# Latents in one pass over eight token groups, layer-norm statistics by ones-matrix products, in a transformer layer on eight cores

### What is the reference?

```python
h = layernorm(x)                                  # no weight, eps 1e-5
cq = rms_norm(h @ w_qa.T, q_a_ln_w)               # 2048 -> 1536, eps 1e-6
ckv = h @ w_kva.T                                 # 2048 -> 512 + 64
k_pe = rope(ckv[..., 512:])                       # one for all heads
ckv_l = rms_norm(ckv[..., :512], kv_a_ln_w)
q = cq @ w_qb.T; kv = ckv_l @ w_kvb.T             # 16 heads
x = x + causal_attention(q, k, v) @ w_o.T
h = layernorm(x)
x = x + fwht(silu(h @ W1.T) * (h @ W3.T)) @ W2.T  # 2048 -> 8192 -> 2048
```

### What does the change do?

Both passes become one loop over the eight groups, in the order `GO`; groups 0 to 3 are the core's own and get sixteen latent tiles (four for keys and values, twelve for queries), the others four. The input is loaded once, with two buffers, from a layout in which each partition's part of a group lies in one piece; the token-major loads, `bn_stats`, the transposes and the two barriers are gone. The sum of squares of the input is a sum over sixteen products of a ones matrix with squares that VectorE writes to a ring of three slots; the mean comes from 64 columns of 1/2048 that stand behind the 64 rotary columns of `wkva_b`; the sum of squares of each latent tile goes through the same ring, one tile behind. The mean is taken out by one product with `raw`. The rsqrt of the layer norm is not applied to the latents: it cancels against the rms norm but for the epsilon, which `tsum_ve` carries. ScalarE copies the latent tiles out of PSUM, and, in all eight head pairs, the value tiles, which VectorE did before. The products for the key maximum move between those of the first pair's values.

```diff
+GO = (4, 5, 0, 6, 1, 7, 2, 3)
+NRING = 3
...
+    xb = [at(LOW + 36864 + 16384 * i, f"xb{i}", [128, DC * 512], BF16) for i in range(2)]
+    ring = [at(LOW + 69632 + 1024 * i, f"ring{i}", [128, 512], BF16) for i in range(NRING)]
+    wsq = at(LOW + 72704, "wsq", [128, QLR], BF16)
...
+        g.dma_start(wkva_b[:].rearrange("p (c q) -> p c q", q=WKV)[:, :, 0:KVW],
+                    wkvaP.rearrange("p (c q) -> p c q", q=KVW)).then_inc(wkva_full, 16)
+        g.dma_start(xb[0][:], xg[GO[0], :, :]).then_inc(x_full[0], 16)
+        g.dma_start(rotk_b[:], rotk_i).then_inc(rconst, 16)
+        g.dma_start(wspe[:], idk_i).then_inc(rconst, 16)
+        g.dma_start(xb[1][:], xg[GO[1], :, :]).then_inc(x_full[1], 16)
...
-        for g0 in range(NG):
-            if g0:
-                g.wait_ge(A1.lat_mm, 5 * g0)
-            g.dma_start(A1.xb[:], xf.rearrange("(c p) t -> p c t", p=128)[:, :, g0 * 512:(g0 + 1) * 512]
-                        ).then_inc(A1.x_full, 16)
-            if g0 == 0:
-                load_stats(g, A1, xt, 0)
-            if g0 + 1 < NG:
-                load_stats(g, A1, xt, g0 + 1)
...
-        g.dma_start(A2.w[:], wqaT.rearrange("(c p) q -> p c q", p=128)).then_inc(A2.w_full, 16)
...
+        for n in range(2, NG):
+            g.wait_ge(z_mm, ZI[n - 1, 0])
+            g.wait_ge(sq_wr, RING["X", n - 2, DC - 1] + 1)
+            g.dma_start(xb[n % 2][:], xg[GO[n], :, :]).then_inc(x_full[n % 2], 16)
+            if n == 2:
+                for k in range(QC // 4):
+                    g.dma_start(wqa_b[:, k * 4 * DC * 128:(k + 1) * 4 * DC * 128], wqaP[k, :, :]
+                                ).then_inc(wqa_full[k], 16)
...
+        t.wait_ge(wkva_full, 16)
+        for dc in range(DC):
+            t.matmul(bank[6][:, :], ones_b[:], wkva_b[:, dc * WKV:dc * WKV + KVLR],
+                     start=(dc == 0), stop=(dc == DC - 1))
+        for dc in range(DC):
+            mm = t.matmul(bank[7][:, 0:DR], ones_b[:], wkva_b[:, dc * WKV + KVLR:dc * WKV + KVW],
+                          start=(dc == 0), stop=(dc == DC - 1))
+        mm.then_inc(ws_mm, 1)
+        for n in range(NG):
+            own = GO[n] < NBLK
+            t.wait_ge(x_full[n % 2], 16 * (n // 2 + 1))
+            if n:
+                t.wait_ge(kr1, n)
+                t.wait_ge(msq_ev, n)
+            for dc in range(DC):
+                mm = t.matmul(bank[5][:, :], wkva_b[:, dc * WKV + KVLR:(dc + 1) * WKV],
+                              xb[n % 2][:, dc * 512:(dc + 1) * 512], start=(dc == 0), stop=(dc == DC - 1))
+            mm.then_inc(p_mm, 1)
+            if n:
+                zsum_pe(t, n - 1, 15 if GO[n - 1] < NBLK else 3)
+            for dc in range(4):
+                xsum_pe(t, n, dc)
+            ztile_pe(t, n, 0)
+            for dc in range(4, 8):
+                xsum_pe(t, n, dc)
+            ztile_pe(t, n, 1)
+            zsum_pe(t, n, 0)
+            for dc in range(8, 12):
+                xsum_pe(t, n, dc)
+            ztile_pe(t, n, 2)
+            zsum_pe(t, n, 1)
+            for dc in range(12, 16):
+                xsum_pe(t, n, dc)
+            ztile_pe(t, n, 3)
+            zsum_pe(t, n, 2)
+            for kind in ("H", "L"):
+                k = RING[kind, n, 0]
+                t.wait_ge(sq_wr, k + 1)
+                t.matmul(bank[4][:, :], sel_b[:], ring[k % NRING][:], start=False, stop=(kind == "L")
+                         ).then_inc(sq_rd, 1)
+            if own:
+                for m in range(4, 16):
+                    if n == GO.index(0) and m % 4 == 0:
+                        wsum_pe(t, m // 4 - 1)
+                    ztile_pe(t, n, m)
+                    zsum_pe(t, n, m - 1)
+        zsum_pe(t, NG - 1, 15)
+        t.wait_ge(gconst, 16 * 5)
...
+    def ztile_pe(t, n, m):
+        zi = ZI[n, m]
+        b = zi % 4
+        if zi >= 4:
+            t.wait_ge(z_ev, zi - 3)
+        for dc in range(DC):
+            w = (wkva_b[:, dc * WKV + m * 128:dc * WKV + (m + 1) * 128] if m < KC else
+                 wqa_b[:, ((m - KC) * DC + dc) * 128:((m - KC) * DC + dc + 1) * 128])
+            t.matmul(bank[b][:, :], w, xb[n % 2][:, dc * 512:(dc + 1) * 512], start=(dc == 0), stop=False)
+        if m == 0:
+            t.wait_ge(raw_ev, n + 1)
+            t.wait_ge(msq_ev, n + 1)
+            if n == 0:
+                t.wait_ge(ws_ev, 4)
+            t.matmul(bank[5][:, :], wspe[:], raw[:], start=True, stop=True).then_inc(pc_mm, 1)
+            if n:
+                t.wait_ge(kr2, n)
+            t.matmul(bank[7][:, :], rotk_b[:], raw[:], start=True, stop=True).then_inc(krot_mm, 1)
+        if m >= KC and n == GO.index(0):
+            t.wait_ge(ws_ev, 4 + (m - KC) // 4 + 1)
+        ws = wskv[:, m * 128:(m + 1) * 128] if m < KC else wsq[:, (m - KC) * 128:(m - KC + 1) * 128]
+        t.matmul(bank[b][:, :], ws, raw[:], start=False, stop=True).then_inc(z_mm, 1)
+
+    def xsum_pe(t, n, dc):
+        k = RING["X", n, dc]
+        t.wait_ge(sq_wr, k + 1)
+        if dc == 0 and n:
+            t.wait_ge(vs_ev, n)
+        t.matmul(bank[4][:, :], ones_b[:], ring[k % NRING][:], start=(dc == 0), stop=False).then_inc(sq_rd, 1)
+
+    def zsum_pe(t, n, m):
+        k = RING["Z", n, m]
+        q = int(m >= KC)
+        t.wait_ge(sq_wr, k + 1)
+        if m in (0, KC):
+            if TI[n, q]:
+                t.wait_ge(t_ev, TI[n, q])
+            else:
+                t.wait_ge(ws_ev, 4)
+        t.matmul(bank[6][:, :], ones_b[:], ring[k % NRING][:], start=(m in (0, KC)), stop=(m in (KC - 1, 15))
+                 ).then_inc(sq_rd, 1)
+
+    def wsum_pe(t, k):
+        t.wait_ge(wqa_full[k], 16)
+        t.wait_ge(kr2, GO.index(0) + 1)
+        if k:
+            t.wait_ge(ws_ev, 4 + k)
+        wv = wqa_b[:].rearrange("p (m d c) -> p m d c", d=DC, c=128)
+        for dc in range(DC):
+            mm = t.matmul(bank[7][:, :], ones_b[:], wv[:, 4 * k:4 * k + 4, dc, :],
+                          start=(dc == 0), stop=(dc == DC - 1))
+        mm.then_inc(ws_mm, 1)
+
...
+        for n in range(NG):
+            own = GO[n] < NBLK
+            pown = n > 0 and GO[n - 1] < NBLK
+            if n:
+                zsq_ve(v, n - 1, 15 if pown else 3)
+            for dc in range(4):
+                xsq_ve(v, n, dc)
+            if pown:
+                tsum_ve(v, n - 1, 1)
+            elif n:
+                kadd_ve(v, n - 1)
+                tsum_ve(v, n - 1, 0)
+            for dc in range(4, 8):
+                xsq_ve(v, n, dc)
+            if n:
+                for m in range(4):
+                    norm_ve(v, n - 1, int(pown), m)
+            zsq_ve(v, n, 0)
+            for dc in range(8, 12):
+                xsq_ve(v, n, dc)
+            if pown:
+                for m in range(4, 8):
+                    norm_ve(v, n - 1, 1, m)
+            krope_ve(v, n)
+            zsq_ve(v, n, 1)
+            for dc in range(12, 16):
+                xsq_ve(v, n, dc)
+            if pown:
+                for m in range(8, 12):
+                    norm_ve(v, n - 1, 1, m)
+            zsq_ve(v, n, 2)
+            msplit_ve(v, n)
+            if own:
+                zsq_ve(v, n, 3)
+                kadd_ve(v, n)
+                tsum_ve(v, n, 0)
+                zsq_ve(v, n, 4)
+                zsq_ve(v, n, 5)
+                for m in range(4):
+                    norm_ve(v, n, 0, m)
+                for m in range(6, 15):
+                    zsq_ve(v, n, m)
+        zsq_ve(v, NG - 1, 15)
+        tsum_ve(v, NG - 1, 1)
+        for m in range(QC):
+            norm_ve(v, NG - 1, 1, m)
+        v.drain()
         v.memset(kaugB[0:64, :], 0.0)
         v.drain()
...
-                v.tensor_copy(sl, bank[mc % 2][:, :]).then_inc(A1.lat_ev, 1)
-                v.wait_ge(A1.lat_ev, 5 * g0 + mc + 1)
-                if KC * g0 + mc:
-                    v.wait_ge(A1.lat_nm, KC * g0 + mc)
-                v.tensor_mul(A1.sqb[:], sl, sl).then_inc(A1.lat_sq, 1)
...
-            for i in range(16):
-                v.wait_ge(v_mm, 16 * hp + i + 1)
-                v.tensor_copy(v_b[:, i * 512:(i + 1) * 512], bank[i % 4][:, :]).then_inc(v_ev, 1)
...
+    def xsq_ve(v, n, dc):
+        k = RING["X", n, dc]
+        if dc == 0:
+            v.wait_ge(x_full[n % 2], 16 * (n // 2 + 1))
+        if k >= NRING:
+            v.wait_ge(sq_rd, k - NRING + 1)
+        sl = xb[n % 2][:, dc * 512:(dc + 1) * 512]
+        v.tensor_mul(ring[k % NRING][:], sl, sl).then_inc(sq_wr, 1)
...
+    def zsq_ve(v, n, m):
+        k = RING["Z", n, m]
+        v.wait_ge(z_ev, ZI[n, m] + 1)
+        v.wait_ge(sq_rd, k - NRING + 1)
+        v.tensor_mul(ring[k % NRING][:], z_tile(n, m), z_tile(n, m)).then_inc(sq_wr, 1)
...
+    def tsum_ve(v, n, q):
+        last = 15 if q else KC - 1
+        v.wait_ge(sq_rd, RING["Z", n, last] + 1)
+        v.wait_ge(vs_ev, n + 1)
+        if not q:
+            v.wait_ge(krope_add, n + 1)
+        elif NBEF[n, q]:
+            v.wait_ge(norm_ev, NBEF[n, q])
```

(248 more changed lines are left out.)

235 lines of the change are left out of this document (36 added, 199 removed).

### What did one profiled run look like?

The page is one execution under the profiler, slowest core; times in us unless marked ns, Lnnn a source line. Parts: engine busy times, 40 slices in busy tenths (PEclk is TensorE's granted clock), DMA queues, the critical chain, the costliest instruction groups (busy, mean ns, idle before and its releaser), DMA issues.

```text
span 5919.2 us, 68649 instructions; the slowest of 8 cores (5873.7 to 5919.2 us)
## 1 busy us (share of the span) xinstructions
PE 5097.6 (86%) x23840; PEld 2329.3 (39%) x23840; DVE 1554.2 (26%) x2940; ACT 1155.7 (20%) x2140; POOL 157.2 (3%) x282
## 2 busy tenths in 40 slices
PE   2444366699999999999998888899999999999999
PEld 0111122244454445444433333344444444444444
DVE  3333222333322333232543333321000111111000
ACT  0000000065566556653210000000000000000000
POOL 0000000000000000000000000000000000000000
PEclk6666677799999999999999999999999999999999
DMA  5333511100000000044566666664334444343332
GB/s 86 60 60 54 89 29 29 40 18 17 10 15 19 16 17 12 15 87 104 152 127 131 128 129 128 130 126 109 114 109 114 75 72 78 72 75 79 105 116 89
DMA packets 203845, 449.02 MB, mean 76 GB/s; under 512 B 14400, under 2 KB 125120, under 8 KB 177344
## 3 DMA queue, kind: packets, MB, share of 16 engines
q0 software_dynamic: 67872, 253.16, 24.8%
q1 hardware_dynamic: 117216, 157.91, 8.8%
q10 hardware_dynamic: 18432, 33.56, 1.8%
HBM read 614.36 MB, written 78.64 MB: 117 GB/s over the span
## 4 chain that ended last, share of the span: by engine, by line
PE 79%; DMA 9%; DVE 7%; issue 3%; DVEq 1%; ACT 1%; POOL 0%; SPq 0%; ACTq 0%; POOLq 0%
PE pb L714 15%; PE pb L676 14%; PE pb L685 14%; PE pb L882 4%; PE pb L884 4%; PE pb L850 4%; PE pb L612 4%; DMA xtt<-xt 4%; PE pb L653 3%; PE pb L572 3%; PE pb L812 2%; DMA w2in<-w2t 2%; PE pb L856 2%; PE pb L761 2%; PE pb L853 2%
## 5 line engine op out<-in xcount | busy, mean ns | idle before, releaser
L676 PE MATMUL pb<-lnf,w13s 128*128 128x512 bf16 x4096 | 947.4, 385 | 0.0
L685 PE MATMUL pb<-lnf,w13s 128*128 128x512 bf16 x4096 | 925.9, 379 | 0.0
L714 PE MATMUL pb<-Hbuf,w2c 128*128 128x512 bf16 x4096 | 884.7, 379 | 0.0
L1236 ACT ACTIVATE pt_b<-pb 128x512 bf16<-128x512 f32 (+3 forms) x1280 | 641.2, 531 | 234.0 <-PE pb L856 100.0
L1258 ACT ACTIVATE sil<-pb 128x512 bf16<-128x512 f32 x256 | 152.7, 597 | 2314.8 <-PE pb L676 1849.1
L676 PEld LDWEIGHTS pb<-lnf,w13s 128*128 128x128 bf16 x4096 | 402.3, 99 | 493.3 <-issue 29.8
L685 PEld LDWEIGHTS pb<-lnf,w13s 128*128 128x128 bf16 x4096 | 400.7, 98 | 483.4
L714 PEld LDWEIGHTS pb<-Hbuf,w2c 128*128 128x128 bf16 x4096 | 400.6, 98 | 483.3 <-issue 0.5
L1127 DVE TENSOR_TENSOR Hbuf<-pb,sil 128x512 bf16<-128x512 f32 x256 | 177.0, 692 | 1439.6 <-PE pb L685 1438.3
L882 PE MATMUL pb<-pt_b,v_b 128*128 128x512 bf16 (+3 forms) x1280 | 445.5, 348 | 25.6 <-ACT pt_b L1236 16.6
L884 PE MATMUL pb<-pt_b,ones_b 128*128 128x512 bf16 (+3 forms) x1280 | 445.8, 348 | 0.0
(11 more groups left out here) (159 smaller groups left out, 3703.7 us busy)
## 6 DMA issues: line engine op xcount, KB each, us to landing
w13s<-w POOLq DMA_DIRECT2D x128, 1024.0 KB, 8.8
w2c<-w2f_s SPq DMA_DIRECT2D x64, 1024.0 KB, 4.9
w2in<-w2t POOLq DMA_DIRECT2D x64, 512.0 KB, 11.4
w2f_s<-w2st SPq DMA_DIRECT2D x128, 256.0 KB, 8.4
xbf<-xf POOLq DMA_DIRECT2D x8, 2048.0 KB, 21.0
xtt<-xt POOLq DMA_DIRECT2D x32, 512.0 KB, 6.1
xo<-xof SPq DMA_DIRECT2D x64, 256.0 KB, 4.0
y_s<-y1st SPq DMA_DIRECT2D x64, 256.0 KB, 3.1
```

The lines of the kernel that those rows point to most:

```text
L676: mm = t.matmul(bank[2 * nn][:, :], w13s[fc % 2][:, dc * 128:(dc + 1) * 128], lnf[:, dc * GRP + nn * 512:dc * GRP + nn * 512 + 512], start ...
L685: mm = t.matmul(bank[2 * nn + 1][:, :], w13s[fc % 2][:, (DC + dc) * 128:(DC + dc + 1) * 128], lnf[:, dc * GRP + nn * 512:dc * GRP + nn * 5 ...
L714: mm = t.matmul(bank[4 * (dq % 2) + 2 * mc + nn][:, :], w2c[chunk_slot(c)][:, jj * DQW + mc * 128:jj * DQW + (mc + 1) * 128], Hbuf[:, j * ...
L1236: s.activation(pt_b[i % NPT][:, coff:512], bank[i % 4][:, coff:512], ACT.Exp).then_inc(p_exp, 1)
```

### How fast was the old version?

| what | us |
|---|---|
| time, median of 3 (lowest to highest) | 5940.69 (5920.31 to 6675.46) |
| profiled execution, its own time | 5920.76 |
| its span, slowest of 8 cores (5873.7 to 5919.2) | 5919.2 |
| TensorE busy | 5097.6 (86%) |
| VectorE busy | 1554.2 (26%) |
| ScalarE busy | 1155.7 (20%) |
| chain that ended last: TensorE, DMA, VectorE | 79%, 9%, 7% |
| load of one input group `xbf<-xf`, issue to landing, median of 8 | 21.0 |

### What was expected?

The front was taken as bound by waits, with no engine full; 391 + 46 + 77, about 515 us, replaces 1163, saving 648 from 5920.8, so about 5275 us, range 5205 to 5400.

### Did it help?

New time over old: 0.884, so faster.

The changed kernel takes 5249.3 us in the profiled execution (span 5247.5 us, against 5919.2 before). The ratio of its time to that of the kernel before is 0.884, with a 95% interval of 0.879 to 0.890; it leaves out executions in which the cores of a die ran at a lower granted clock, which are in the median of all six, 5399.4 us; the times further down leave them out too, and rest on one execution where neither a second time nor an interval is given.

The account below looks back on a forecast made before the run.

Parts of the forecast that it names:

- The main cause: Front, up to the first value-projection product: no engine is full, the time goes into waits; removing them saves 648 us.
- waits in turn: Front: waits one after another for token-major tiles, squares of latent tiles, single-buffered input and, between passes, weights.
- 1808 products at 0.216 us, 391 us: New front: 1728 products in eight groups plus 80 for weight sums, at the feed-forward's full-clock price, 391 us.
- 46 us ahead of the first group: Start of the front: 25.39 us for weights and about 21 us for the first input group.
- 30 us for the ring of three slots and for scalings: Front: estimated 30 us added for the three-slot ring of squares and for scalings that delay squares.
- 30 us for products at the low clock early on: Early front: estimated 30 us added because products run at the low clock.
- 17 us at the end: End of the front: estimated 17 us added where VectorE's last scalings and memsets hold up the key maximum.
- Nothing for the value copies on ScalarE: Head pairs: moving the value evictions to ScalarE was counted as no change in time.
- 515 us: New front with its added estimates: 391 + 46 + 77, about 515 us, in place of 1163 us.
- The way to the other side: Front: 224 ring products each wait 1.54 us at half clock; kernel about 5930 us; chance of slower 0.01.

### Why was the prediction right, and where its steps were off?

The main cause is shown. The front of the kernel, up to the first product of the value projection, shrank from 1163 to 466 us, because TensorE waits 59.5 us there instead of 614 and is busy 406 us instead of 548 with as many products. In the kernel before, two small products stand behind the latent tiles: the mean product, on one row, takes the mean out of a tile, and the norm product, with one column, sums its squares over partitions. Going from the kernel before to the changed one part by part, the end of the front moved so (us):

| kernel | front ends | TensorE waits | TensorE busy |
|---|---|---|---|
| before | 1163.0 | 614 | 548 |
| without token-major loads and `bn_stats` | 906.8 | 366 | 538 |
| and two input buffers | 848.3 | 302 | 542 |
| and full-size products for mean and norm | 763.7 | 300 | 460 |
| changed kernel | 465.7 | 59.5 | 406 |

The statistics were the largest part that was tried by itself: 256 us. The last step, 298 us, holds what is left: one pass instead of two, without the barriers and the second wait for weights (51 us in the row above), without the transposes (63 us of waits for them), and with norm products one tile behind (130 us of waits, now 31 for all products of the ring). Of these only the last was tried alone: with the norm products of the 48 query tiles put back behind their own tile the changed kernel took 78 us more. How the remaining part divides between the one pass and the rest stays open.

**The reading of the front as waits in turn** was right, and the runs show that they do stand behind each other: without statistics the waits for the input grew from 24 to 68 us. (The 138.2 us of idle VectorE are those ahead of the first pass's token-major tiles; with the second pass's it is 155.)

**1808 products at 0.216 us, 391 us** in all, was right: 406 us for 1809 in the trace. But the forecast only set the full-speed price, and gave no reason why products that had been slow should reach it, beyond being dense. The short waits alone had not made them slow. With mean and norm products of full size, and every wait kept, the kernel before took 5823 us against 5921, and its busy time in the front fell by 87 us, while the waits stayed (613 us for 614). That is a cause that the forecast did not have. The changed kernel's front has no product of one row or one column; as the forecast did not count on that, the right size of this term is in part luck. Long waits do cost speed: in the changed kernel with one input buffer, sixteen products behind a wait of 15.63 us took 5.95 us, where 3.6 is usual.

**46 us ahead of the first group** were 34.5 us, and 6 us of those are products that my 391 us held already; the weights landed after 22.1 us, and the input, issued right behind them, about 12 us later.

**30 us for the ring of three slots and for scalings** had about the right size for a wrong reason. Waits in the groups came to 31 us, but the ring's own were 6.2 us, 25 waits of up to 0.25 us. Two of the others, 9.7 and 10.2 us, came from VectorE's wait for the sine table of the next group: its load is issued when the rotary tile before it is done, and took 21.30 and 21.82 us, while an input group and the query weights were loaded (DMA share 1.03 from 80 to 100 us, 1.02 from 100 to 120). The chain that ended last in the changed kernel (start, us, what) shows both:

```profile
68.06 21.30 DMA sinb<-sinf
...
104.28 21.82 DMA sinb<-sinf
```

With one input buffer the median of these eight loads is 2.9 us, with two it is 10.4; in the kernel before it was 8.9. The Trainium skill says in "DMA: Bandwidth & Descriptors", section "Issuing engines are not separate DMA queues", that transfers started from different engines run on the same 16 DMA engines and interleave. The trace agrees: a 128 KB load from SyncE's queue took 21 us beside transfers of the GpSimd queue. That giving the tables a second buffer would take these 20 us away was not tried.

**30 us for products at the low clock early on** were at most 15: 406 us busy against 391. **17 us at the end** were 16.3 in one wait for the key maximum, where VectorE's last scalings and memsets stood, as forecast. **Nothing for the value copies on ScalarE** was right: the eight pairs from the first score product on took 1484.8 us against 1484.5.

Together the front and what it gives back were forecast at 515 us and measured at 483 (466 and 17 to the first key product), 31 us less, most of it in the start and in the low clock. About 6 us were lost again behind attention, so the time was 5249 us and not 5275.

**The way to the other side**, every ring product waiting 1.54 us and the clock at half for it, coupled two things that do not go together in this kernel. With norm products directly behind their tile the wait came back, about 1.5 us, and the clock stayed at 1.00.

### What carries over to other kernels?

Before pricing a stage by its largest wait, ask which wait ends next to last: with the statistics taken out alone the input load came out, and the gain was 256 of 697 us. A wait costs its length, and sometimes the speed of the products behind it; compare the same group of products behind short waits in two places, and if they differ, look at what TensorE does beside the wait. Small loads that go round a loop through another engine may be worth issuing a turn ahead when large loads are in flight; that was not tried here.

### What did the runs show of the hardware that was not expected?

Two runs of the kernel before with two input buffers and without the statistics have the same wait of 1.54 us behind each latent tile and differ in the products beside it. Where these used one row and one column of the array, 37 of 85 groups of sixteen 128x512 products took 5.2 to 5.4 us and 32 took 3.6 us (granted clock 0.84 from 660 to 760 us, a mean over stretches at its two levels). Where they were full size, with 127 rows of zeros in one of them, 73 of 86 took 3.6 us. In the kernel before, with only that edit, the granted clock from 800 to 830 us, in the middle of a query group, was 1.00, and the whole kernel became 97 us shorter, though it does more arithmetic.
